# Merges of the small levels: column tiles of 32 and two halves with banks of their own

## The chip, the cores and the metric

The kernel runs as one program on the 8 cores of one Trainium2 chip. The metric is device time in microseconds (us) of the slowest core. Every core does the whole first layer of its batch element (two cores share one element) and its share of the layers after it.

## The reference, cut to what matters

The model has two pre-norm layers, each an attention and a feed-forward part. The change lies in the first attention, a gated delta rule over 16 heads and 512 tokens:

```
x = x + _L0_attn_ref(_layernorm(x), ...)   # the delta rule, where the change lies
x = x + _L0_ffn_ref(_layernorm(x), ...)    # 8 experts, one of them per token, and a shared one
x = x + _L1_attn_ref(_layernorm(x), ...)   # softmax attention with ALiBi
x = x + _L1_ffn_ref(_layernorm(x), ...)    # 16 experts, 4 per token, after an attention of its own

def step(S, inp):                          # one token of the delta rule, per head
    qt, kt, vt, gt, bt = inp
    S = S * jnp.exp(gt)[..., None]
    err = jnp.einsum('bhk,bhkv->bhv', kt, S)
    delta = bt[..., None] * (vt - err)
    S = S + kt[..., None] * delta[:, :, None, :]
    ot = jnp.einsum('bhk,bhkv->bhv', qt, S)
    return (S, ot)
```

The kernel doesn't step through tokens. It cuts the sequence into 4 chunks of 128 tokens. The corrections inside a chunk obey a triangular system of 128 x 128, whose inverse is built by merging: blocks of 1 token become blocks of 2, then 4, up to 128.

## The kernel before, in words

`delta_block` works through 4 groups of 4 heads. One head and one chunk make a **cell**, so a group has 16 cells (`CELLS`). Five engines run programs of their own and meet through semaphores; each executes its instructions in the order written. TensorE (PE) multiplies into PSUM banks, VectorE (DVE) and ScalarE (ACT) empty them, GpSimd (POOL) scales keys by decays, and SyncE (SP) issues the loads.

For each group PE's order is: gates and transposes (`gates`, `norm`, `turn_values`), then `diagonal`, `pairs(0)` and `pairs(1)`, then a loop over the five small levels l = 0 to 4 (`SMALL`), then the joins of blocks of 32 and 64 (`join_a`, `join_b`, `far_a`, `far_b`), then the scan over the four chunks. In the loop PE issues, for each level:

1. `merge_a(l)`: for each cell one matmul with the 128 x 128 block-diagonal matrix `Bd` as the weights and the inverse so far, `Tc` (128 x 32), as the moving operand, into `bankY`;
2. a **filler**: two `turn_values` for l < 2, else a `project` of the next group's weights (none in the last group);
3. `merge_b(l)` (for l > 0): for each cell one matmul with `R` (128 x 128) as the weights and `Ysb` (128 x 32) moving, into `bankD`;
4. `pairs(l + 2)`, which works in column tiles of 32 already: each cell takes four matmuls whose weights have 32 columns, one for each quarter of the output's partitions. At l = 3 stand `near_pairs` instead, and after the loop `far_pairs`.

`take_a` on DVE scales `bankY` into `Ysb`; `take_b` subtracts `bankD` from `Tc` and transposes 32 x 32 blocks of it into `Rc`; `spread_r` on ACT copies `Rc` into the diagonal of `R` by four copies, and `spread_b` makes `Bd` of `Bc` in the same way (two buffers). DVE has more in this loop: `scale_q(l + 3)`, `take_values` or `conv` (three taps) of the next group's projection, and `take_pairs(l + 2)`. POOL's `scale(k)` makes the scaled keys that `pairs(k)` reads; it waits for `pairs(k - 2)`, whose buffer it overwrites, and for the decay that SP's `load_decay(k)` brings into `dec[k % 2]`.

A PSUM bank is handed on through `Units`: a list of its uses in order, each with the semaphore that says when it was emptied. `free(x)` is what PE waits for before it writes, `full(x)` what a reader waits for. In the merges only banks Y and D are written; banks T and Z lie idle there (T and Z are used by `norm` before, and by the joins and the scan after).

The recorded line of nearly all of PE's matmuls is L907, that of the helper `mm`. An f32 matmul leaves two matmul records and two records of weight loads.

Of the kernel before, what the change touches and what calls it, by code (L numbers as in the profile page):

```python
# [6 lines left out]
P = 128  # L7
# [305 lines left out]
def delta_block(nc, X, XT, beta, ident, decay_dram, w, dw, gw):  # L313
# [13 lines left out]
    with ExitStack() as ctx:  # L327
# [77 lines left out]
        bv_ready, ktm_ready = sem("bv_ready"), sem("ktm_ready")  # L405
        diag_ready, pairs_ready, b_ready = sem("diag_ready"), sem("pairs_ready"), sem("b_ready")
        near_pairs_ready, far_pairs_ready = sem("near_pairs_ready"), sem("far_pairs_ready")
        y_ready, far_y_ready = sem("y_ready"), sem("far_y_ready")
        T_ready, R_ready = sem("T_ready"), sem("R_ready")
        aqk_spread, tm_spread, R_spread = sem("aqk_spread"), sem("tm_spread"), sem("R_spread")  # L410
        Bd_spread, R_cleared = sem("Bd_spread"), sem("R_cleared")
# [52 lines left out]
        def y_units():  # L464
            order = []
            for g in range(GROUPS):
                order += [(("gate", g, b), (gate_added, TPB * g + b + 1)) for b in range(1, TPB, 2)]
                order += [(("a", g, l), (y_ready, (SMALL + 1) * g + l + 1)) for l in range(SMALL + 1)]
                order += [(("far", g, h), (far_y_ready, 2 * g + h + 1)) for h in range(2)]
                order += [(("y", g, c), (R1_ready, (TPB - 1) * g + c)) for c in range(1, TPB)]  # L470
            return order

        def d_units():
            order = []
            for g in range(GROUPS):
                order += [(("gate", g, b), (gate_added, TPB * g + b + 1)) for b in range(0, TPB, 2)]
                order += [(("t", g, l), (T_ready, SMALL * g + l + 1)) for l in range(1, SMALL)]
                order += [(("join", g), (tm_joined, g + 1))]
                order += [(("o", g, c), (y_gated, TPB * g + c + 1)) for c in range(TPB)]
            return order  # L480

        def t_units():
            order = []
            for g in range(GROUPS):
                order += [(("norm", g, m), (squared, 2 * SLOTS * g + m + 1)) for m in range(0, 2 * SLOTS, 2)]
                order += [(("join", g), (r_joined, g + 1))]
                order += [(("far", g, h), (r_whole, 2 * g + h + 1)) for h in range(2)]
                order += [(("u", g, c), (U_ready, TPB * g + c + 1)) for c in range(TPB)]
            return order

        def z_units():

            def turn(g, c):
                return ("turn", g, c), (yT_ready, TPB * g + c + 1)

            order = []
            for g in range(GROUPS):
                if g:
                    order += [turn(g - 1, TPB - 1)]
                order += [(("norm", g, m), (squared, 2 * SLOTS * g + m + 1)) for m in range(1, 2 * SLOTS, 2)]  # L500
                order += [turn(g, c) for c in range(TPB - 1)]
            return order + [turn(GROUPS - 1, TPB - 1)]

# [28 lines left out]
        def cells(bank, n):  # L532
            return bank.rearrange("p (i n) -> p i n", n=n)
# [10 lines left out]

        def gate_units(b):
            return DU if b % 2 == 0 else YU

        def norm_units(m):
            return TU if m % 2 == 0 else ZU
# [152 lines left out]
        def _(act):  # L702
# [52 lines left out]
            def body(grp, more):  # L755
# [15 lines left out]
                def spread_b(l):  # L771
                    k = SMALL * grp + l
                    act.wait_ge(b_ready, k + 1)
                    if k >= 2:
                        act.wait_ge(*YU.full(("a", *divmod(k - 2, SMALL))))
                    for j in range(NEARS):
                        last = nc.scalar.activation(Bd[k % 2][near(j), :, near(j)], Bc[l][near(j), :, :], ACT.Copy)  # L777
                    last.then_inc(Bd_spread, 1)
# [59 lines left out]
                    last = nc.scalar.activation(Aqk[near(j), :, near(j)], Aqc[near(j), :, :], ACT.Copy)  # L838
                last.then_inc(aqk_spread, 1)
                take_far(0)  # L840
                act.wait_ge(T_ready, SMALL * (grp + 1))
                nc.scalar.activation(Tm[near(0), :, near(0)], Tc[near(0), :, :], ACT.Copy)
                nc.scalar.activation(Tm[near(1), :, near(1)], Tc[near(1), :, :], ACT.Copy).then_inc(tm_spread, 1)
                take_far(1)
# [59 lines left out]
        def _(pe):  # L904

            def mm(out, lhsT, rhs, first=True, last=True):
                return nc.tensor.matmul(out, lhsT, rhs, start=first, stop=last)  # L907
# [45 lines left out]
            def body(grp, more):  # L953
# [87 lines left out]

                def merge_a(l):

                    x = ("a", grp, l)
                    pe.wait_ge(Bd_spread, SMALL * grp + l + 1)
                    if l:
                        pe.wait_ge(T_ready, SMALL * grp + l)
                    pe.wait_ge(*YU.free(x))
                    for t in range(CELLS):
                        last = mm(bankY[:, t * NEAR:(t + 1) * NEAR], Bd[(SMALL * grp + l) % 2][:, t, :],  # L1050
                                  Tc[:, t, :] if l else near_eye[:, :])
                    last.then_inc(Y_written, 1)

                def merge_b(l):

                    pe.wait_ge(y_ready, (SMALL + 1) * grp + l + 1)
                    pe.wait_ge(R_spread, SMALL * grp + l)
                    pe.wait_ge(*DU.free(("t", grp, l)))
                    for t in range(CELLS):
                        last = mm(bankD[:, t * NEAR:(t + 1) * NEAR], R[:, t, :], Ysb[:, t, :])  # L1060
                    last.then_inc(D_written, 1)

                def join_a():

                    pe.wait_ge(near_pairs_ready, 2 * (grp + 1))
                    pe.wait_ge(T_ready, SMALL * (grp + 1))
                    pe.wait_ge(*YU.free(("a", grp, SMALL)))
                    for t in range(CELLS):
                        for j in (0, 2):
                            last = mm(bankY[near(j + 1), t * NEAR:(t + 1) * NEAR], B5[near(j), t, :], Tc[near(j), t, :])  # L1070
                    last.then_inc(Y_written, 1)

                def join_b():

                    pe.wait_ge(y_ready, (SMALL + 1) * (grp + 1))
                    pe.wait_ge(R_ready, SMALL * (grp + 1))
                    pe.wait_ge(*DU.free(("join", grp)))
                    for t in range(CELLS):
                        last = mm(bankD[near(1), t * NEAR:(t + 1) * NEAR], Rc[near(1), t, :], Ysb[near(1), t, :])
                    last.then_inc(D_written, 1)  # L1080
                    pe.wait_ge(*TU.free(("join", grp)))
                    for t in range(CELLS):
                        for j in (0, 2):
                            last = mm(bankT[near(j), t * NEAR:(t + 1) * NEAR], Ysb[near(j + 1), t, :],
                                      Rc[near(j + 1), t, :])
                    last.then_inc(T_written, 1)
# [154 lines left out]
        def _(dve):  # L1241
# [67 lines left out]
            def body(grp, more):  # L1309
# [54 lines left out]
                    nc.vector.copy_predicated(upper(Aqc[:, :, :], s), own.bitcast(I32), bank[:, 1]  # L1364
                                              ).then_inc(pairs_ready, 1)

                def take_a(l):

                    dve.wait_ge(*YU.full(("a", grp, l)))
                    nc.vector.tensor_tensor(Ysb[:, :, :], cells(bankY[:, :], NEAR),  # L1370
                                            cc[:, :].unsqueeze(2).broadcast_to([P, CELLS, NEAR]),
                                            ALU.mult).then_inc(y_ready, 1)

                def take_b(l):

                    s = 1 << l
                    t = Tc[:, :, :]
                    if l:
                        x = ("t", grp, l)
                        dve.wait_ge(*DU.full(x))  # L1380
                        nc.vector.tensor_tensor(lower(t, s), lower(t, s), lower(cells(bankD[:, :], NEAR), s),  # L1381
                                                ALU.subtract).then_inc(T_ready, 1)
                    else:
                        dve.wait_ge(y_ready, (SMALL + 1) * grp + 1)
                        nc.vector.tensor_tensor(t, near_eye[:, :].unsqueeze(1).broadcast_to([P, CELLS, NEAR]),
                                                Ysb[:, :, :], ALU.subtract).then_inc(T_ready, 1)
                    dve.wait_ge(T_ready, SMALL * grp + l + 1)
                    dve.wait_ge(R_spread, SMALL * grp + l)
                    nc.vector.transpose(flat(Rc[:, :, :]), flat(t)).then_inc(R_ready, 1)  # L1389

                if grp:
                    mean_squares(grp - 1, TPB - 1)
# [18 lines left out]
                take_pairs(1)  # L1411
                dve.wait_ge(norm_ready, 2 * grp + 1)
                for l in range(SMALL):
                    take_a(l)
                    take_b(l)
                    if l + 3 < LEVELS:
                        scale_q(l + 3)
                    if l < 2:
                        take_values(2 * l)
                        take_values(2 * l + 1)  # L1420
                    elif more:
                        conv(l - 2, grp + 1)
                    if l + 2 < SMALL:
                        take_pairs(l + 2)
                take_a(SMALL)
                if more:
                    conv(SLOTS - 1, grp + 1)
                for h in range(2):
# [1235 lines left out]
```

## Time and profile before

| what | value |
|---|---|
| time, median of 3 runs | 1211.16 us (1201.77 to 1223.2) |
| the profiled execution: time, span of the slowest core | 1202.78 us, 1201.0 us |
| spans of the 8 cores | 1179.8 to 1201.0 us |
| TensorE busy with matmuls, with weight loads | 1077.5 us (90%), 815.2 us (68%) |
| VectorE, ScalarE, GpSimd busy | 520.3, 469.3, 325.5 us |
| mean granted TensorE clock of that core | 0.828 of full |

All rows are of core 2, the slowest of the profiled execution. Times in rows count from the start of its span. The delta rule takes the span from about 14 us to about 717 us. The granted clock is either 0.50 of full (1.2 GHz) or 1.00 (2.4 GHz); values between are a mean over a stretch.

### The profile page before, as it was taken

Reading aid. Unit: us, or ns where it says so; the run is one execution under the profiler, and the core shown is the slowest. Engines: PE = TensorE matmul, PEld = TensorE weight load, DVE = VectorE, ACT = ScalarE, POOL = GpSimd, SP = SyncE. Lnnn points to the kernel's source line nnn. Section 1 sums busy time; section 2 is a strip of 40 time slices with the busy share of each in tenths; the row PEclk is TensorE's granted clock in tenths of the full one; section 3 lists DMA queues with packets and bytes.
Section 4 is the critical chain, followed back from the end, with each engine's and each line's share of the span. In section 5 each row is a group of like instructions: output and inputs, shape, how many; then the busy total and the mean of one; then the engine's idle time right before and its main releaser. Section 6 shows DMA issues by size and latency. Waiting matters only on the chain. (4 is left out here: it accounts for less than half of the span.)

```text
span 1201.0 us, 22360 instructions; the slowest of 8 cores (1179.8 to 1201.0 us)
## 1 busy us (share of the span) xinstructions
PE 1077.5 (90%) x9132; PEld 815.2 (68%) x9146; DVE 520.3 (43%) x1095; ACT 469.3 (39%) x1203; POOL 325.5 (27%) x191
## 2 busy tenths in 40 slices
PE   5779999979989699989799879998499899997998
PEld 3259886679866498866799765555355566665665
DVE  5843234733337432347321222324688423334433
ACT  2563254552445532545522432112388243333111
POOL 0457141464314451414733220002570000000000
PEclk8775568965689755689755888999799999999999
DMA  4273112152122511110411003140372004000332
GB/s 111 90 212 106 53 37 71 64 155 67 61 56 68 139 67 52 37 70 3 145 65 57 1 10 123 53 121 8 109 202 105 1 1 146 1 1 1 97 109 65
DMA packets 56053, 88.19 MB, mean 73 GB/s; under 512 B 6320, under 2 KB 25104, under 8 KB 55952
## 3 DMA queue, kind: packets, MB, share of 16 engines
q1 hardware_dynamic: 55680, 86.50, 23.0%
q8 instruction: 73, 1.20, 0.4%
q10 hardware_dynamic: 272, 0.26, 0.1%
q14 instruction: 28, 0.23, 0.1%
HBM read 82.56 MB, written 4.19 MB: 72 GB/s over the span
## 5 line engine op out<-in xcount | busy, mean ns | idle before, releaser
L640 POOL TENSOR_TENSOR KQ<-KT,dec 128x2048 f32<-128x2048 f32 x28 | 132.3, 4725 | 122.9 <-PE bankQ L907 77.1
L907 PE MATMUL bankP<-XT,W 128*128 128x512 f32 x192 | 114.0, 725 | 20.1 <-DVE VT L1260 11.3
L907 PEld LDWEIGHTS bankD<-Ysb,R 128*128 128x128 f32 x512 | 97.9, 295 | 11.5 <-issue 8.7
L907 PE MATMUL bankY<-Tc,Bd 128*128 128x32 f32 x512 | 101.0, 374 | 0.0
L907 PEld LDWEIGHTS bankY<-Tc,Bd 128*128 128x128 f32 x512 | 98.9, 300 | 1.1
L907 PE MATMUL bankD<-Ysb,R 128*128 128x32 f32 x512 | 96.3, 364 | 2.3 <-DVE Ysb L1370 2.3
L789 ACT ACTIVATE R<-Rc 32x256 f32<-32x256 f32 (+1 forms) x80 | 36.9, 462 | 156.1 <-DVE Rc L1389 155.3
L907 PE MATMUL bankQ<-KQ 128*32 128x32 f32 (+2 forms) x2944 | 76.1, 244 | 23.4 <-issue 21.6
L907 PEld LDWEIGHTS bankQ<-KQ 128*32 128x32 f32 (+1 forms) x2944 | 69.4, 153 | 27.9 <-issue 24.5
L907 PEld LDWEIGHTS bankP<-XT,W 128*128 128x128 f32 x192 | 39.6, 228 | 61.9 <-issue 30.3
L1711 PE MATMUL e_bank_d<-e_dn,e_hT 128*128 128x256 f32 (+1 forms) x288 | 77.1, 398 | 0.0
L1711 PEld LDWEIGHTS e_bank_d<-e_dn,e_hT 128*128 128x128 f32 (+1 forms) x288 | 50.0, 188 | 26.1 <-issue 21.6
L1750 ACT ACTIVATE e_sg<-e_bank_g 128x512 f32<-128x512 f32 (+1 forms) x36 | 17.6, 490 | 122.0 <-PE e_bank_g L1697 122.0
L1762 DVE TENSOR_TENSOR e_hT<-e_sg,e_bank_u 128x512 f32<-128x512 f32 (+2 forms) x54 | 27.1, 506 | 80.7 <-PE e_bank_u L1697 65.7
L1381 DVE TENSOR_TENSOR Tc<-Tc,bankD 128x256 f32<-128x256 f32 x16 | 6.7, 421 | 123.3 <-PE bankD L907 123.3
L668 POOL TENSOR_TENSOR yrs<-yms,mhalf 128x4 f32<-128x4 f32 x16 | 16.2, 1011 | 161.6 <-DVE yms L1281 161.6
L2092 ACT ACTIVATE c_s<-c_s,c_nmax 128x512 f32<-128x512 f32 x64 | 45.9, 717 | 34.0 <-DVE c_nmax L2160 33.8
L1370 DVE TENSOR_TENSOR Ysb<-bankY,cc 128x512 f32<-128x512 f32 x24 | 16.6, 691 | 97.6 <-PE bankY L907 97.6
L777 ACT ACTIVATE Bd<-Bc 32x512 f32<-32x512 f32 x80 | 50.1, 627 | 17.4 <-DVE Bc L1363 16.3
L1330 DVE TENSOR_TENSOR KQ<-QT,dec 128x1024 f32<-128x1024 f32 x28 | 46.7, 1669 | 15.7 <-DMA dec<-decay 15.2
L2160 DVE CUSTOM_DVE_ANT_0 c_s<-c_bank_s,c_table 128x512 f32<-128x512 f32 x64 | 43.6, 685 | 11.7 <-remote 9.0
L1951 POOL TENSOR_SCALAR c_table<-c_dist,c_slopes 128x896 f32<-128x896 f32 x16 | 41.2, 2586 | 20.1 <-DVE c_nmax L2160 20.1
(305 smaller groups left out, 2108.5 us busy)
## 6 DMA issues: line engine op xcount, KB each, us to landing
dec<-decay SPq DMA_DIRECT2D x144, 256.0 KB
e_gu<-in_L_ffn_gate_up SPq DMA_DIRECT2D x18, 368.0 KB, 3.1
e_gu<-in_L_ffn_gate_up SPq DMA_DIRECT2D x9, 512.0 KB, 3.9
e_dn<-in_L_ffn_down SPq DMA_DIRECT2D x36, 128.0 KB, 3.3
l_W<-in_L_ffn_kv_wT SPq DMA_DIRECT2D x8, 512.0 KB, 8.5
decay<-KQ SPq DMA_DIRECT2D x9, 256.0 KB, 2.0
W<-in_L_attn_Wv SPq DMA_DIRECT2D x4, 512.0 KB, 4.8
W<-in_L_attn_Wk SPq DMA_DIRECT2D x4, 512.0 KB, 6.1
```

What stands on the lines that cost most here:

```text
L640: nc.gpsimd.tensor_tensor(KQ[k % 2][:, 0, :], KT[:, :], d, ALU.mult).then_inc(scaled, 1)
L777: last = nc.scalar.activation(Bd[k % 2][near(j), :, near(j)], Bc[l][near(j), :, :], ACT.Copy)
L789: last = nc.scalar.activation(to, of, ACT.Copy)
L907: return nc.tensor.matmul(out, lhsT, rhs, start=first, stop=last)
L1330: nc.vector.tensor_tensor(up(KQ[k % 2][:, 1, :], s), up(QT[:, :], s), up(dec[:, k % 2, :], s), ALU.mult).then_inc(q_scaled, 1)
L1370: nc.vector.tensor_tensor(Ysb[:, :, :], cells(bankY[:, :], NEAR), cc[:, :].unsqueeze(2).broadcast_to([P, CELLS, NEAR]), ALU.mult).then_inc ...
L1711: last = nc.tensor.matmul(bank_d[n % 2][:, i, :], hT[e % 2][0:q, f, t * P:(t + 1) * P], dn[j][0:q, f, :], start=(f == 0), stop=(f == FC - 1))
L1750: nc.scalar.activation(sg[f][0:q, :], src, ACT.Silu).then_inc(silu_done, 1)
L1762: nc.vector.tensor_tensor(hT[e % 2][0:q, f, :], sg[f][0:q, :], bank_u[f][0:q, 0:tokens], ALU.mult).then_inc(h_ready, 1)
L1951: nc.gpsimd.tensor_scalar(table[:, h % TABLES, :], aw.dist[:, :], aw.slopes[:, h:h + 1], None, ALU.mult).then_inc(table_ready, 1)
L2092: nc.scalar.activation(s[u % R][:, :], s[u % R][:, :], ACT.Exp, scale=-1.0, bias=nmax[:, u % R:u % R + 1], accum_out=sums[:, g, it, a:a + ...
L2160: nc.vector.tensor_tensor_reduce(out=s[u % R][:, :], in0=bank_s[u % SB][:, :], in1=table[:, h % TABLES, off:off + T], scale=1.0, scalar=3. ...
```

## The change

Each merge's matmul of a cell with 128 weight columns becomes four matmuls with 32 weight columns each, which write the four quarters of the output's partitions, as `pairs` does. The 16 cells go in two halves of eight. The first half of `merge_a` writes bank Y and the second bank Z; the halves of `merge_b` write D and T. Each half has its own place in the banks' lists, its own wait on PE and its own emptying instruction on DVE, so `y_ready` and `T_ready` count twice per level, and the join's `Ysb` gets a semaphore of its own. The transposition into `Rc` stays whole and becomes `turn_blocks`. The diff's core:

```diff
-                order += [(("a", g, l), (y_ready, (SMALL + 1) * g + l + 1)) for l in range(SMALL + 1)]
+                order += [(("a", g, l, 0), (y_ready, 2 * (SMALL * g + l) + 1)) for l in range(SMALL)]
+                order += [(("join", g), (join_y_ready, g + 1))]
...
+                order += [(("t", g, l, 1), (T_ready, 2 * (SMALL * g + l) + 2)) for l in range(1, SMALL)]
...
+                order += [(("a", g, l, 1), (y_ready, 2 * (SMALL * g + l) + 2)) for l in range(SMALL)]
...
+        def product_units(h):
+            return (YU, DU) if h == 0 else (ZU, TU)
...
-                        act.wait_ge(*YU.full(("a", *divmod(k - 2, SMALL))))
+                        act.wait_ge(*ZU.full(("a", *divmod(k - 2, SMALL), 1)))
...
                 def merge_a(l):
-                    x = ("a", grp, l)
                     pe.wait_ge(Bd_spread, SMALL * grp + l + 1)
-                    if l:
-                        pe.wait_ge(T_ready, SMALL * grp + l)
-                    pe.wait_ge(*YU.free(x))
-                    for t in range(CELLS):
-                        last = mm(bankY[:, t * NEAR:(t + 1) * NEAR], Bd[(SMALL * grp + l) % 2][:, t, :],
-                                  Tc[:, t, :] if l else near_eye[:, :])
-                    last.then_inc(Y_written, 1)
+                    for h in range(2):
+                        x, units = ("a", grp, l, h), product_units(h)[0]
+                        if l:
+                            pe.wait_ge(T_ready, 2 * (SMALL * grp + l - 1) + h + 1)
+                        pe.wait_ge(*units.free(x))
+                        for i in range(EIGHT):
+                            t = EIGHT * h + i
+                            for j in range(NEARS):
+                                last = mm(units.tile(x)[near(j), i * NEAR:(i + 1) * NEAR],
+                                          Bd[(SMALL * grp + l) % 2][:, t, near(j)],
+                                          Tc[:, t, :] if l else near_eye[:, :])
+                        last.then_inc(units.written, 1)
                 def merge_b(l):
-                    for t in range(CELLS):
-                        last = mm(bankD[:, t * NEAR:(t + 1) * NEAR], R[:, t, :], Ysb[:, t, :])
...
+                        for i in range(EIGHT):
+                            t = EIGHT * h + i
+                            for j in range(NEARS):
+                                last = mm(units.tile(x)[near(j), i * NEAR:(i + 1) * NEAR], R[:, t, near(j)], Ysb[:, t, :])
+                        last.then_inc(units.written, 1)
...
                 for l in range(SMALL):
-                    take_a(l)
-                    take_b(l)
+                    for h in range(2):
+                        take_a(l, h)
+                    for h in range(2):
+                        take_b(l, h)
+                    turn_blocks(l)
...
-                take_a(SMALL)
+                take_join()
```

## Rows read from the trace of the kernel before

**Rows 1.** The page, parts 1 and 3: busy time and DMA queues

```profile
PE 1077.5 (90%) x9132; PEld 815.2 (68%) x9146; DVE 520.3 (43%) x1095; ACT 469.3 (39%) x1203; POOL 325.5 (27%) x191
...
q8 instruction: 73, 1.20, 0.4%
```

**Rows 2.** Stretches: length, engines' busy time (instructions), clock, DMA share, GB/s

```profile
85.50:171.10 85.60, 85.59 (x780) 78.23 (x780) 27.17 (x41) 26.53 (x51) 41.44 (x14) 0.52 0.23 78
254.10:327.30 73.20, 73.19 (x782) 66.42 (x784) 26.50 (x38) 26.59 (x51) 31.58 (x13) 0.62 0.25 81
416.60:502.20 85.60, 85.60 (x780) 78.23 (x780) 25.13 (x39) 26.50 (x51) 36.24 (x13) 0.52 0.18 63
584.70:659.90 75.20, 72.85 (x768) 71.28 (x768) 18.24 (x29) 23.68 (x46) 31.55 (x13) 0.55 0.21 75
...
398.40:416.60 18.20, 6.92 (x394) 6.16 (x393) 7.60 (x6) 8.88 (x40) 8.82 (x5) 0.76 0.65 169
571.40:584.70 13.30, 5.68 (x394) 4.93 (x393) 3.96 (x6) 8.92 (x40) 8.79 (x5) 0.90 0.57 157
```

**Rows 3.** Timeline of PE, merges of group 0: start, us, what, count of records

```profile
92.35 1.95 PE L981 MATMUL bankP<-ident,VT 128*128 128x128 f32 x8
94.23 1.94 PE L907 MATMUL bankQ<-KQ 128*32 128x32 f32 x128
96.10 7.04 PE L907 MATMUL bankY<-Tc,Bd 128*128 128x32 f32 x32
...
120.21 3.76 PE L907 MATMUL bankP<-XT,W 128*128 128x512 f32 x4
123.76 4.09 PE L907 MATMUL bankD<-Ysb,R 128*128 128x32 f32 x32
127.78 1.80 PE L907 MATMUL bankQ<-KQ 128*32 128x32 f32 x128
...
167.54 3.68 PE L907 MATMUL bankQ<-KQ 128*64 128x128 f32 x16
```

**Rows 4.** Timeline of PE ahead of group 1's merges; [idle before, releaser]

```profile
240.37 1.30 PE L907 MATMUL bankQ<-QT,KT 128*32 128x32 f32 x128
241.52 0.33 PE L907 MATMUL bankQ<-KQ 128*32 128x32 f32 x14
244.30 1.81 PE L907 MATMUL bankQ<-KQ 128*32 128x32 f32 x114 [2.46 <-issue]
246.05 1.12 PE L972 MATMUL bankT<-ident,QT 128*128 128x128 f32 x4
246.95 0.89 PE L972 MATMUL bankZ<-ident,QT 128*128 128x128 f32 x4
247.77 0.26 PE L907 MATMUL bankQ<-KQ 128*32 128x32 f32 x4
250.02 1.38 PE L907 MATMUL bankQ<-KQ 128*32 128x32 f32 x124 [2.00 <-issue]
```

**Rows 5.** Timeline of PE at the same place in groups 2 and 3

```profile
407.75 0.85 PE L907 MATMUL bankQ<-KQ 128*32 128x32 f32 x43 [7.27 <-issue]
...
414.80 0.97 PE L907 MATMUL bankQ<-KQ 128*32 128x32 f32 x53 [3.18 <-issue]
...
576.10 1.07 PE L907 MATMUL bankQ<-KQ 128*32 128x32 f32 x100 [2.51 <-issue]
...
580.13 1.14 PE L907 MATMUL bankQ<-KQ 128*32 128x32 f32 x110 [1.63 <-issue]
```

**Rows 6.** Groups by line, 82 to 190 us: busy, mean ns | idle before, releasers

```profile
L789 ACT ACTIVATE R<-Rc 32x256 f32<-32x256 f32 (+1 forms) x20 | 9.2, 462 | 37.5 <-DVE Rc L1389 37.3
...
L1370 DVE TENSOR_TENSOR Ysb<-bankY,cc 128x512 f32<-128x512 f32 x6 | 4.1, 691 | 20.6 <-PE bankY L907 20.6
...
L1389 DVE STREAM_TRANSPOSE Rc<-Tc 128x512 f32<-128x512 f32 x5 | 3.6, 712 | 0.2
...
L1381 DVE TENSOR_TENSOR Tc<-Tc,bankD 128x256 f32<-128x256 f32 x4 | 1.7, 421 | 33.6 <-PE bankD L907 33.6
```

More of the change, by code:

```diff
@@ L407, in delta_block @@
         near_pairs_ready, far_pairs_ready = sem("near_pairs_ready"), sem("far_pairs_ready")
-        y_ready, far_y_ready = sem("y_ready"), sem("far_y_ready")
+        y_ready, far_y_ready, join_y_ready = sem("y_ready"), sem("far_y_ready"), sem("join_y_ready")
         T_ready, R_ready = sem("T_ready"), sem("R_ready")
@@ L476, in d_units @@
                 order += [(("gate", g, b), (gate_added, TPB * g + b + 1)) for b in range(0, TPB, 2)]
-                order += [(("t", g, l), (T_ready, SMALL * g + l + 1)) for l in range(1, SMALL)]
+                order += [(("t", g, l, 0), (T_ready, 2 * (SMALL * g + l) + 1)) for l in range(1, SMALL)]
                 order += [(("join", g), (tm_joined, g + 1))]
@@ L546, in gate_units, with half, half_bank @@
             return DU if b % 2 == 0 else YU
+        def product_units(h):
+            return (YU, DU) if h == 0 else (ZU, TU)
+        def half(ap, h):
+            return ap[:, EIGHT * h:EIGHT * (h + 1), :]
+        def half_bank(bank):
+            return cells(bank[:, 0:EIGHT * NEAR], NEAR)
         def norm_units(m):
@@ L840, in body @@
                 take_far(0)
-                act.wait_ge(T_ready, SMALL * (grp + 1))
+                act.wait_ge(T_ready, 2 * SMALL * (grp + 1))
                 nc.scalar.activation(Tm[near(0), :, near(0)], Tc[near(0), :, :], ACT.Copy)
@@ L1054, in merge_b @@
                 def merge_b(l):
-                    pe.wait_ge(y_ready, (SMALL + 1) * grp + l + 1)
                     pe.wait_ge(R_spread, SMALL * grp + l)
-                    pe.wait_ge(*DU.free(("t", grp, l)))
-                    for t in range(CELLS):
-                        last = mm(bankD[:, t * NEAR:(t + 1) * NEAR], R[:, t, :], Ysb[:, t, :])
-                    last.then_inc(D_written, 1)
+                    for h in range(2):
+                        x, units = ("t", grp, l, h), product_units(h)[1]
+                        pe.wait_ge(y_ready, 2 * (SMALL * grp + l) + h + 1)
+                        pe.wait_ge(*units.free(x))
+                        for i in range(EIGHT):
[3 more added lines that the diff above has]
+                        last.then_inc(units.written, 1)
@@ L1063, in join_a @@
                 def join_a():
                     pe.wait_ge(near_pairs_ready, 2 * (grp + 1))
-                    pe.wait_ge(T_ready, SMALL * (grp + 1))
-                    pe.wait_ge(*YU.free(("a", grp, SMALL)))
+                    pe.wait_ge(T_ready, 2 * SMALL * (grp + 1))
+                    pe.wait_ge(*YU.free(("join", grp)))
                     for t in range(CELLS):
@@ L1073, in join_b @@
                 def join_b():
-                    pe.wait_ge(y_ready, (SMALL + 1) * (grp + 1))
+                    pe.wait_ge(join_y_ready, grp + 1)
                     pe.wait_ge(R_ready, SMALL * (grp + 1))
@@ L1365, in take_pairs, with take_a @@
                                               ).then_inc(pairs_ready, 1)
-                def take_a(l):
-                    dve.wait_ge(*YU.full(("a", grp, l)))
+                def take_a(l, h):
+                    x, units = ("a", grp, l, h), product_units(h)[0]
+                    dve.wait_ge(*units.full(x))
+                    nc.vector.tensor_tensor(half(Ysb, h), half_bank(units.tile(x)),
+                                            cc[:, EIGHT * h:EIGHT * (h + 1)].unsqueeze(2).broadcast_to([P, EIGHT, NEAR]),
+                                            ALU.mult).then_inc(y_ready, 1)
@@ new lines, in take_b @@
+                def take_b(l, h):
+                    s = 1 << l
+                    t = half(Tc, h)
+                    if l:
+                        x, units = ("t", grp, l, h), product_units(h)[1]
+                        dve.wait_ge(*units.full(x))
+                        nc.vector.tensor_tensor(lower(t, s), lower(t, s), lower(half_bank(units.tile(x)), s),
+                                                ALU.subtract).then_inc(T_ready, 1)
+                    else:
+                        dve.wait_ge(y_ready, 2 * SMALL * grp + h + 1)
+                        nc.vector.tensor_tensor(t, near_eye[:, :].unsqueeze(1).broadcast_to([P, EIGHT, NEAR]),
+                                                half(Ysb, h), ALU.subtract).then_inc(T_ready, 1)
@@ L1370, in take_a, with turn_blocks, take_join @@
+                def turn_blocks(l):
+                    dve.wait_ge(T_ready, 2 * (SMALL * grp + l + 1))
+                    dve.wait_ge(R_spread, SMALL * grp + l)
+                    nc.vector.transpose(flat(Rc[:, :, :]), flat(Tc[:, :, :])).then_inc(R_ready, 1)
+                def take_join():
+                    dve.wait_ge(*YU.full(("join", grp)))
                     nc.vector.tensor_tensor(Ysb[:, :, :], cells(bankY[:, :], NEAR),
                                             cc[:, :].unsqueeze(2).broadcast_to([P, CELLS, NEAR]),
-                                            ALU.mult).then_inc(y_ready, 1)
@@ L1374, in take_b @@
[L1374 to L1389, printed above, removed]
+                                            ALU.mult).then_inc(join_y_ready, 1)
@@ L1413, in body @@
                 for l in range(SMALL):
-                    take_a(l)
-                    take_b(l)
+                    for h in range(2):
+                        take_a(l, h)
+                    for h in range(2):
+                        take_b(l, h)
+                    turn_blocks(l)
                     if l + 3 < LEVELS:
```

## The prediction

> **What bounds the kernel now.** I read the page first: PE is busy for 90% of the span [rows 1], so I looked for the stretches in which the merges stand, and what PE does in them. The table by stretches has one from the first merge of each group to its `join_a` [rows 2]. These four last 85.60, 73.20, 85.60 and 75.20 us, 319.6 us together, and PE is busy in 317.2 of them. DVE, ACT and POOL are each busy for at most half. So PE's queue sets the time there, and the others wait for PE: DVE's idle time before both merge products ends with PE [rows 6].
>
> The timeline of PE then tells what a merge costs [rows 3]. It takes 7.04 us, or 6.85 from start to start (92.35 less the stretch's start at 85.50), for 32 records; one that follows a projection takes 4.09. The granted clock explains the two: it is 0.52 to 0.62 of full over these stretches [rows 2], mostly the lower level of 1.2 GHz, and higher for a while after a projection, the densest work here. Weight loads fill 78.23 of the 85.60 us: PE is loading 128 columns of weights to move 32. `pairs` beside it has 128 records, with weights of 32 columns, moving 32, and all 128 rows as in the merges. It takes 1.87 us from start to start (94.23 to 96.10). That is the form that the merges get.
>
> The third view is PE's timeline just ahead of the merges, where such records follow one another with little between [rows 4, 5]. There PE stops in the middle of `pairs` for 2.46 and 2.00 us, put down to "issue", with no engine named. Between the ends of these stops, at 244.30 and 250.02, lie 114 + 4 + 4 + 4 = 126 matmul records, and as many loads: 252 instructions. The page's DMA queue for instructions carries 73 packets of 16 KB, and PE has 18,278 instructions, 250 per packet [rows 1]. I read the stops as PE's code arriving late, one packet at a time: a packet cost 5.72 us there, 7.05 us in group 2 (407.75 to 414.80) and 4.03 us in group 3 (576.10 to 580.13), with the DMA engines 0.57 to 0.65 busy around the last two [rows 2].
>
> **The change, part by part.**
>
> *Removed and added on PE.* There are 36 merges (five `merge_a` and four `merge_b` per group). Each goes from 32 records to 128, thus 6.85 to 1.87 us at the lower clock. What a group does between merges is 85.60 - 8 x 6.85 - 4.02 = 26.8 us in group 0 (one merge, 123.76 to 127.78, ran fast). With nine merges of 1.87 that is 43.6 us if nothing else limits PE; in group 3, without three projections of 3.55 (120.21 to 123.76), 33.0. The four stretches would be 163.8 us, a gain of 155.8.
>
> *Code.* A merge becomes 128 matmuls and 128 loads, a packet of code. Nine merges and three `pairs` of a group are twelve packets; run time for each is 1.87 us, which is less than a packet cost in any stop that I have seen. The cost F of a packet in the merges is not shown, because there a packet lasts long enough now. Its ends are no cost at all (1.87, the run time) and 7.05. I take 4.0: the nearest row is 4.03, where the DMA engines were least busy of the two. In the merges they are 0.18 to 0.25 busy [rows 2], about 0.35 once the same bytes move in two thirds of the time. A packet that contains a filler takes the longer of F and run time: projection and merge 5.42 (three), near or far pairs and merge 1.87 + 3.56 = 5.43 (two; far pairs end with the stretch at 171.10). The first two fillers, 1.88 each with a merge of 1.87, give 3.75, below F. A group then takes 7 x 4.0 + 3 x 5.42 + 2 x 5.43 = 55.1 us, and group 3 10 x 4.0 + 2 x 5.43 = 50.9: 216.2 us in all. Gain 319.6 - 216.2 = **103.4 us**.
>
> The Trainium skill says in Runtime: NRT & Kernel Launch, section Instruction fetch mechanics, that code comes in 16 KiB blocks of 256 instructions, the next being fetched while the current one runs, and that this is hidden by the pace of issue. The size agrees with the rows; that it is hidden doesn't, by the 2.0 to 7.3 us above, and by that rule the sum would be the 155.8 us.
>
> *Halves.* Splitting an emptying costs a start more: two of 256 columns take 2 x 0.421 against 0.691 for one of 512 [rows 6], so 0.15 us, twice a level. DVE's 27.2 us become 28.5 of 55. In return the first half's emptying lies beside the second half's products. I cost both at nothing: the cover is PE's stretch. Without it, it would be 36 x 0.15 = 5.4 us.
>
> *The chain that was hidden.* After `merge_b` ends: half a subtraction (under 0.42), transposition 0.71, four copies into `R` at 0.46: 3.0 us [rows 6]. PE has `pairs` and the next `merge_a` meanwhile, 3.7 us without the fetch and 8 with it. Hidden, but with less room; if it showed in all 16 places at once it would cost at most 3.0 x 16 = 48 us.
>
> *Moved waits.* `spread_b`'s wait goes from Y's product to Z's second half, the same point of PE's order; ACT's queue behind it is unchanged. Banks Z and T were emptied by `norm` ahead of the merges and are next wanted by the joins and the scan, after them. POOL's scalings and SP's decay loads get the same waits earlier. POOL is busy for 31.6 to 41.4 us of a stretch [rows 2], which fits into 55. No price for these.
>
> **Sum.** 1202.8 - 103.4 = 1099.4 us against the profiled execution, whose time is close to the lowest of the three runs. Their median is 0.7% above it, so 1099.4 x 1.007 = **1107 us**.
>
> **Rivals.**
>
> A. *No fetch limit*: code arrives in time away from the busy DMA engines. For it: no stop inside the merges now. Against: nowhere there do two packets follow one another at this pace. 1202.8 - 155.8 = 1047, x 1.007 = **1054**.
>
> B. *Slower code*: the decay loads, squeezed together, hold the packets up as ahead of the merges. At F = 5.72, all twelve packets over their run times, 4 x 12 x 5.72 = 274.6 us, a gain of 45: **1166**. From there to no gain lies the rest of this case.
>
> C. *Slower than before*, the same queue carried on: from F = 319.6 / 48 = 6.66 us the stretches are longer than now. Group 2's 7.05 throughout gives 338.4, 18.8 more, **1230**; over 2% slower needs F above 7.2. Against it: in groups 1 and 3 the price was lower, and the stretches' DMA share is below half of that.
>
> D. *The tiles don't overlap*: the four quarter matmuls load one after another, four loads of 32 columns being one of 128. Merges stay at 6.85, and nothing changes: **1211**. `pairs` speaks against it, four to a cell in 1.87 / 16 = 0.12 us. In TensorE: Matmul & The Clock Gate, section Part 3, the Trainium skill says that a load overlaps matmuls in flight only if its row group differs. These tiles all use the same rows, so D would follow. The 128 loads of `pairs` in 1.87 us disagree.
>
> **How the numbers follow.** Chances: forecast (F from 3 to 5.72) 0.62, A 0.20, B 0.08, C 0.04, D 0.06. About 2% is what a measurement of this kernel can tell from no change; 2% faster is below 1187. The forecast and A are that, and most of B: faster 0.88. D, the end of B and the start of C lie within 2%: 0.09. Slower 0.03. The range goes from A with a little more, a clock at the upper level for part of the time, 1045, to the forecast's end at F = 5.72, 1166.
>
> **What would show it.** In the changed profile: merges of 128 records; PE idle by "issue" inside merges and `pairs` of the small levels, 2 us at a time and 250 instructions apart (under 0.5 us means A; 4 and more B); 27 more packets in the instruction queue; stretches near 55 us. DVE named before a merge would mean that the chain has come out. Merges of about 7 us mean D. The scan after the merges should be as long as now. I'd be wrong, too, if POOL's scaled keys were late and PE waited for `KQ`.

## The result and the profile after

The changed kernel takes 1135.42 us (median of 4 runs, 1132.15 to 1141.33), against 1207.42 for the kernel before (4 runs). The ratio is 0.942, 95% interval 0.936 to 0.949. I had forecast 1107, with a range of 1045 to 1166: the direction and the range hold, and the gain is 72 us, two thirds of what I expected. In some executions the cores of one die run at a lower granted clock and take longer; ratios leave these executions out, and rows are read on a core of an undisturbed die.

The stretches that the forecast was about, first merge to `join_a`, answer to [rows 2]. They are of core 1, the slowest of the profiled execution, whose span is 1134.4 us. Columns as there; the last line is the sum over the four stretches, then means.

```profile
83.60:146.40 62.80, 37.97 (x1668) 29.03 (x1656) 31.20 (x50) 24.90 (x47) 31.52 (x11) 0.69 0.32 110
228.00:289.25 61.25, 38.91 (x1644) 29.78 (x1645) 28.15 (x47) 24.69 (x47) 30.94 (x13) 0.72 0.29 98
371.50:433.85 62.35, 39.08 (x1665) 29.79 (x1656) 28.81 (x49) 25.41 (x49) 24.35 (x10) 0.64 0.31 100
520.20:578.80 58.60, 32.22 (x1634) 29.42 (x1635) 21.62 (x39) 24.03 (x46) 25.07 (x10) 0.62 0.27 92
sum 245.00, PE 148.18 PEld 118.01 DVE 109.78 ACT 99.03 POOL 111.88; mean PE 37.05 PEld 29.50 DVE 27.44 ACT 24.76 POOL 27.97
```

They went from 319.6 to 245.0 us, where I had 216.2. PE's busy time in them fell from 317.2 to 148.2 us, and PE, which was idle for 2.4 us there, is now idle for 96.8 us. The list of PE's waits over the whole kernel says for what (who waited for whom; us in total, times, longest), and the page shows the code that it needs:

```profile
PE bankQ L919 <- issue: 51.9, 23, 6.5
PE bankY L919 <- issue: 30.6, 12, 5.5
PE bankZ L919 <- issue: 16.9, 7, 4.5
...
PE bankT L919 <- issue: 10.7, 6, 3.5
PE bankD L919 <- issue: 9.6, 5, 3.4
```

```profile
PE 915.0 (81%) x12602; PEld 640.3 (56%) x12602; DVE 537.9 (47%) x1135; ACT 469.2 (41%) x1203; POOL 324.2 (29%) x191
...
q8 instruction: 100, 1.64, 0.7%
```

The reader is to see three things. "Issue" stands before every bank that merges or `pairs` write, 120 us in these five rows, where the kernel before had 21.6 in the same list, all at `pairs`. Inside the four stretches it is 96.5 us in 44 waits, as good as all of PE's idle time there, and no engine's name stands beside it. And there are 27 more packets of code than in [rows 1], for 6,912 more instructions of PE (twice 12,602 less 9,146): 256 per packet.

In the timeline of PE the stops stand where [rows 4, 5] had them, but now inside the merges, one packet apart. This is group 1:

```profile
237.91 0.57 PE L919 MATMUL bankY<-Tc,Bd 128*32 128x32 f32 x41 [3.88 <-issue]
...
244.96 0.72 PE L919 MATMUL bankD<-Ysb,R 128*32 128x32 f32 x50 [3.40 <-issue]
...
249.77 1.76 PE L919 MATMUL bankQ<-KQ 128*32 128x32 f32 x114 [3.03 <-issue]
...
253.93 0.91 PE L919 MATMUL bankY<-Tc,Bd 128*32 128x32 f32 x51 [2.23 <-issue]
```

From the first to the last of these starts pass 16.02 us for three packets, 5.34 each.

The packets of the instruction queue have times of their own in the trace, and they tie the stops to the code. Between these starts a packet moves from 242.72 to 243.66 us, from 246.50 to 248.37 and from 251.15 to 252.50, and PE goes on 1.30, 1.40 and 1.43 us after each. It is so throughout: each of the 42 stops of over 0.4 us in the four stretches ends 1.24 to 1.57 us after a packet has moved, and the next packet starts 1.0 us or more (up to 4.8) after PE went on.

Where no stop falls into it, a merge is as short as hoped: at a granted clock of 0.50 the first merge of group 3 takes 1.87 us (520.22 to 522.09), and here, at 1.00 (2.4 GHz) after a projection in group 0, one takes 1.21 us from 116.07 to 117.28:

```profile
116.07 0.76 PE L919 MATMUL bankD<-Ysb,R 128*32 128x32 f32 x64
116.68 0.75 PE L919 MATMUL bankT<-Ysb,R 128*32 128x32 f32 x64
117.28 0.48 PE L919 MATMUL bankQ<-KQ 128*32 128x32 f32 x35
```

The delta rule's last output product starts at 638.0 us, where it was at 715.6 before:

```profile
L919 PE MATMUL bankP<-wo,yT x128: 379/379/792, 186.7 to 638.0; 128*128 128x256 f32 x128
```

### The profile page after: what moved, and what is told of

The parts are those of the page before. It is cut to its first block and busy times, and to the rows that moved or that the text cites. A ratio compares the mean times of both kernels' runs of the same rounds, so it can differ in the third digit from the quotient of the medians.

```text
span 1134.4 us, 29358 instructions; the slowest of 8 cores (1115.5 to 1134.4 us)
## 1 busy us (share of the span) xinstructions
PE 915.0 (81%) x12602; PEld 640.3 (56%) x12602; DVE 537.9 (47%) x1135; ACT 469.2 (41%) x1203; POOL 324.2 (29%) x191
## 5 line engine op out<-in xcount | busy, mean ns | idle before, releaser
L919 PE MATMUL bankP<-XT,W 128*128 128x512 f32 x192 | 108.4, 694 | 20.5 <-DVE VT L1280 12.0
L919 PE MATMUL bankQ<-KQ 128*32 128x32 f32 (+2 forms) x2944 | 66.5, 227 | 52.9 <-issue 50.0
L919 PEld LDWEIGHTS bankQ<-KQ 128*32 128x32 f32 (+1 forms) x2944 | 59.1, 136 | 58.1 <-issue 54.4
L801 ACT ACTIVATE R<-Rc 32x256 f32<-32x256 f32 (+1 forms) x80 | 36.8, 460 | 96.8 <-DVE Rc L1413 96.0
L1784 ACT ACTIVATE e_sg<-e_bank_g 128x512 f32<-128x512 f32 (+1 forms) x36 | 17.6, 490 | 124.4 <-PE e_bank_g L1731 124.4
L1350 DVE TENSOR_TENSOR KQ<-QT,dec 128x1024 f32<-128x1024 f32 x28 | 53.8, 1923 | 19.5 <-DMA dec<-decay 19.1
L1280 DVE SCALAR_TENSOR_TENSOR VT<-bankP,cw,VT 128x511 f32<-128x511 f32 (+2 forms) x48 | 35.8, 746 | 19.9 <-ACT VT L722 18.7
L2055 PE MATMUL c_bank_t<-ident,c_s 128*128 128x128 f32 x256 | 42.0, 287 | 2.9 <-ACT c_pT L2119 2.7
L1280 DVE SCALAR_TENSOR_TENSOR QT<-bankP,cw,QT 128x511 f32<-128x511 f32 (+2 forms) x48 | 35.8, 748 | 11.4 <-ACT QT L722 10.2
L1280 DVE SCALAR_TENSOR_TENSOR KT<-bankP,cw,KT 128x511 f32<-128x511 f32 (+2 forms) x48 | 35.5, 747 | 4.6 <-ACT KT L722 3.5
L2047 PE MATMUL c_bank_s<-c_K,c_Q 128*128 128x512 bf16 x64 | 25.0, 398 | 15.1 <-DMA c_K<-qk_parts 15.1
```

What stands on the lines that cost most here:

```text
L801: last = nc.scalar.activation(to, of, ACT.Copy)
L1280: nc.vector.scalar_tensor_tensor(v, PU.tile(x)[:, 0:T - j], cw[:, k, SLOTS * g + b, TAPS - 1 - j:TAPS - j], v, ALU.mult, ALU.add).then_inc ...
L1350: nc.vector.tensor_tensor(up(KQ[k % 2][:, 1, :], s), up(QT[:, :], s), up(dec[:, k % 2, :], s), ALU.mult).then_inc(q_scaled, 1)
L2055: last = nc.tensor.transpose(bank_t[u % 2][:, j * P:(j + 1) * P], s[u % R][:, j * P:(j + 1) * P], ident[:, :])
```

## The experiments

The theory: column tiles make PE's run short, and PE's code, which arrives one packet at a time, takes part of the gain back. Rivals: the halves matter, or run time alone decides and the stops have nothing to do with the length of the code, or the price of a packet is fixed. All ratios are to the kernel before in the same group of runs, times in us are medians. The changed kernel, the first four experiments and the last three stand in three groups, so kernels are best compared by their ratios. The profile of the tiles of 64 is read on core 0, that of the mixture on core 3, the others on the slowest core.

**Halves without tiles.** The halves, banks and waits of the change, with 128 weight columns again:

```diff
-                            for j in range(NEARS):
-                                last = mm(units.tile(x)[near(j), i * NEAR:(i + 1) * NEAR], R[:, t, near(j)], Ysb[:, t, :])
+                            last = mm(units.tile(x)[:, i * NEAR:(i + 1) * NEAR], R[:, t, :], Ysb[:, t, :])
```

(and the same in `merge_a`). Expected:

> The halves with their banks and waits, but each merge's matmul with 128 weight columns, as before the change. Theory (the tiles give the gain, PE's code arriving late takes half of it back): PE loads weights all the time again, the four stretches stay at 310 to 325 us, 1190 to 1215 us, ratio to the kernel before 0.99 to 1.01. Rival (the halves' overlap of products and emptying gives a good part): 1150 to 1180 us, ratio below 0.98.

Measured: ratio 0.999 (0.993 to 1.006), 1211.79 us. The sum over the four stretches:

```profile
sum 319.30, PE 317.84 PEld 294.73 DVE 104.39 ACT 102.50 POOL 134.08; mean PE 79.46 PEld 73.68 DVE 26.10 ACT 25.62 POOL 33.52
```

319.3 us and a busy PE, as before. A merge now stands as two halves of 3.4 us in the timeline, and emptying the first beside the second wins nothing, because PE had other work in that time anyway.

**Tiles without halves.** The kernel before with four tiles per cell, in banks Y and D:

```diff
-                        last = mm(bankD[:, t * NEAR:(t + 1) * NEAR], R[:, t, :], Ysb[:, t, :])
+                        for j in range(NEARS):
+                            last = mm(bankD[near(j), t * NEAR:(t + 1) * NEAR], R[:, t, near(j)], Ysb[:, t, :])
```

(and the same in `merge_a`). Expected:

> Column tiles of 32, but whole merges in banks Y and D, with the waits of before. The code is as long as the changed kernel's. Theory: the same time as the changed kernel, 1125 to 1150 us, ratio 0.93 to 0.955, PE idle by issue for 110 to 130 us in all. Rival (halves matter): 1160 us or more, with DVE named before the merges.

Measured: ratio 0.942 (0.933 to 0.950), 1147.86 us; PE idle by issue for 108 us, just under what I had written. The whole gain is the tiles', within what the ratios can tell; PE's waits name DVE before bank D for 3.2 us in all, and the kernel before has 3.1 of them. What the halves won is small: 2.3 of these 3.1 us stand in group 3, where no filler stands between the merges, and the changed kernel has none there.

**Two tiles of 64.**

```diff
-                            for j in range(NEARS):
-                                last = mm(units.tile(x)[near(j), i * NEAR:(i + 1) * NEAR], R[:, t, near(j)], Ysb[:, t, :])
+                            for of in (LOWER, UPPER):
+                                last = mm(units.tile(x)[of, i * NEAR:(i + 1) * NEAR], R[:, t, of], Ysb[:, t, :])
```

(and the same in `merge_a`). Expected:

> The changed kernel with two tiles of 64 weight columns for each cell instead of four of 32: a merge is half a packet of code, but a longer run, 3.4 us at the lower clock and about 2 at the upper. Theory (code arriving late): the idle time by issue falls from 121 us to 50 to 80 us, run time grows by 30 to 50, and the sum wins: 1090 to 1120 us, ratio 0.90 to 0.93. Rival (run time of the weight loads decides, the stops are something that code length doesn't change): idle by issue stays at 110 us or more and the time is 1160 to 1190 us.

Measured: ratio 0.902 (0.894 to 0.910), 1098.1 us, 37 us below the changed kernel by the medians and 0.040 of the time of before by the ratios. Core 0, sum of the four stretches, and a merge from its timeline:

```profile
sum 193.10, PE 165.74 PEld 143.86 DVE 101.98 ACT 98.45 POOL 96.26; mean PE 41.43 PEld 35.96 DVE 25.50 ACT 24.61 POOL 24.07
```

```profile
86.53 1.92 PE L919 MATMUL bankY<-near_eye,Bd 128*64 128x32 f32 x32 [2.44 <-ACT Bd L789]
88.26 1.90 PE L919 MATMUL bankZ<-near_eye,Bd 128*64 128x32 f32 x32
...
116.09 1.10 PE L919 MATMUL bankT<-Ysb,R 128*64 128x32 f32 x32
```

PE is busy for 17.6 us more than with tiles of 32, less than the 30 to 50 that I expected; a half merge takes 1.73 us at the lower clock (86.53 to 88.26) and 1.03 at the upper (116.09 to 117.12). It is idle for 27.4 us instead of 96.8, 3.4 of them for POOL's scaled keys in group 0. Idle time by issue is 43 us in all, even below the 50 to 80 that I wrote. With wider tiles, so a longer run and half the code, the sum is smaller: run time alone doesn't decide.

**Thin decay loads.** The changed kernel with

```diff
-                        sp.dma_start(dec[:, k % 2, b * T:(b + 1) * T], src).then_inc(dec_loaded[k % 2], 16)
+                        some = T if k < 3 else 32
+                        sp.dma_start(dec[:, k % 2, b * T:b * T + some], src[:, :, 0:some]
+                                     ).then_inc(dec_loaded[k % 2], 16)
```

This kernel leaves out most of the decays of the levels from 3 on. Expected:

> The changed kernel with the decay loads for levels 3 and up cut to 32 of 512 columns (they stay as many, and the decays beyond are stale), so that the DMA engines are nearly free in the merges. Theory (the price of a packet, 4.9 us where I took 4.0, has the decay loads in it): a packet falls to 3.6 to 4.2 us there, 1095 to 1115 us. Rival (a packet's price is fixed, whatever the other DMA traffic): 1130 to 1142 us, as the changed kernel.

Measured: ratio 0.907 (0.897 to 0.917), 1102.66 us, 33 below the changed kernel by the medians and 0.035 of the time of before by the ratios. The stretch of group 1 and the sum, and the same stops as in the changed kernel above:

```profile
227.40:274.90 47.50, 34.96 (x1644) 27.79 (x1644) 26.30 (x47) 25.07 (x48) 28.24 (x12) 0.80 0.06 12
...
sum 197.70, PE 136.14 PEld 110.30 DVE 106.19 ACT 100.15 POOL 111.00; mean PE 34.03 PEld 27.57 DVE 26.55 ACT 25.04 POOL 27.75
```

```profile
235.18 0.57 PE L921 MATMUL bankY<-Tc,Bd 128*32 128x32 f32 x41 [1.97 <-issue]
...
239.25 0.65 PE L921 MATMUL bankD<-Ysb,R 128*32 128x32 f32 x50 [0.27 <-issue]
...
243.20 1.76 PE L921 MATMUL bankQ<-KQ 128*32 128x32 f32 x114 [2.53 <-issue]
...
246.78 0.91 PE L921 MATMUL bankY<-Tc,Bd 128*32 128x32 f32 x51 [1.65 <-issue]
```

PE stops at the very same instructions (41, 50, 114 and 51 records follow, in both), with the DMA engines 0.06 busy instead of 0.29. The three packets take 11.60 us, 3.87 each instead of 5.34. So the stops are the arrival of code over DMA engines that it shares with the loads, and about a quarter of a packet's price here was the decay loads. The packets' own times show where: here they start 1.33, 1.11 and 1.30 us after PE went on, in the changed kernel 4.81, 1.54 and 1.38. The rest stays with the engines nearly free: the start, a move of 0.9 to 1.4 us, and 1.3 to 1.5 us from its end to PE's going on. Of the 47.3 us that the four stretches lose, 35.3 are idle time of PE; the other 12.0 are run time, at a granted clock of 0.70 to 0.80 instead of 0.62 to 0.72.

**Extra code.** Does the length of the code cost by itself? Ahead of each merge stand 32 idle products, in the tiles of 64 and in the halves with 128 columns:

```diff
+                def pad(bank):
+                    for i in range(EIGHT, CELLS):
+                        for j in range(NEARS):
+                            mm(bank[near(j), i * NEAR:(i + 1) * NEAR], near_eye[:, :], near_eye[:, :])
...
+                        if h == 0:
+                            pad(units.tile(x))
```

Expected, of the one and of the other:

> The tiles of 64, and ahead of each merge's first half 32 extra matmuls of the small identity with itself, in column tiles of 32, into a part of the bank that nobody reads: 128 more instructions per merge, which so takes a whole packet of code like the changed kernel's, for little run time (64 records, 0.6 to 0.9 us by the rate of the diagonal products). Theory (code length costs by itself): stops come back, idle by issue rises from 47 us to 85 to 110, and the time grows by 45 to 65 us to 1143 to 1165. Rival (only the extra products' run time counts): idle by issue stays at 40 to 55 us and the time grows by 22 to 34 us to 1120 to 1132.

> The same extra matmuls ahead of each merge in the kernel with halves and 128 weight columns, where a merge with them is three quarters of a packet but runs for 7 to 8 us. Theory: the code's arrival lies beside the run, no new stops (idle by issue stays at 20 to 30 us), and the time grows by the run time alone, 22 to 34 us, to 1225 to 1245 us. If the extra matmuls cost much more than that here, they are dear in themselves, and pad64 says nothing about code.

Measured: in the tiles of 64, ratio 0.946 (0.931 to 0.961), 1146.24 us, 48 more than without. In the halves with 128 columns, 1.006 (0.999 to 1.014), 1218.18 us, 6 more than without, where I had expected 22 to 34; the two ratios' intervals overlap. The sums, the tiles of 64 first:

```profile
sum 253.50, PE 201.28 PEld 175.66 DVE 104.57 ACT 102.25 POOL 105.56; mean PE 50.32 PEld 43.92 DVE 26.14 ACT 25.56 POOL 26.39
```

```profile
sum 335.60, PE 328.26 PEld 297.95 DVE 100.18 ACT 103.22 POOL 130.45; mean PE 82.06 PEld 74.49 DVE 25.04 ACT 25.80 POOL 32.61
```

The same instructions cost 60.4 us of the stretches in one kernel (253.5 - 193.1) and 16.3 in the other (335.6 - 319.3). In the tiles of 64 PE is busy for 35.5 us more and idle for 24.9 more (52.2 instead of 27.4); idle by issue over the whole kernel goes from 43 to 74 us, not to the 85 to 110 that I expected. In the other kernel PE is busy for 10.4 us more and idle for 5.9. So length of code costs by itself where a packet's run is short, but less than I had it: the run that comes with the code takes the greater part. With them the tiles of 64 have as many instructions and packets as the changed kernel (12,602 matmul records, 100 packets), and they are back beside it, 0.946 against 0.942.

**Whole merges, tiles of 64.** As the tiles of 64, without halves:

```diff
-                        for j in range(NEARS):
-                            last = mm(bankD[near(j), t * NEAR:(t + 1) * NEAR], R[:, t, near(j)], Ysb[:, t, :])
+                        for of in (LOWER, UPPER):
+                            last = mm(bankD[of, t * NEAR:(t + 1) * NEAR], R[:, t, of], Ysb[:, t, :])
```

(against the tiles without halves, and the same in `merge_a`). Expected:

> Tiles of 64 columns with whole merges in banks Y and D, the waits of before. Theory (halves are worth nothing): the same as the tiles of 64 with halves, 1090 to 1110 us. Rival (with fewer stops the halves' overlap begins to count): 1112 us or more, with DVE named before the merges.

Measured: ratio 0.907 (0.891 to 0.923), 1096.26 us, the same as with halves. One row of the waits, 3.1 us in the kernel before, begins to show what the halves are for, but it is small:

```profile
PE bankD L907 <- DVE Ysb L1372: 7.0, 8, 1.0
```

**A mixture.** Tiles of 64 in `merge_a`, of 32 in `merge_b` (only `merge_a`'s lines of the tiles of 64 are taken). Expected:

> The changed kernel with tiles of 64 in merge_a and of 32 in merge_b: half a packet of code more per level than with 64 in both, and a shorter run. Theory: code still costs more than it saves in run time, between the two: 1100 to 1122 us. Rival (with stops down to half, run time decides): 1075 to 1095 us, faster than 64 in both.

Measured: ratio 0.926 (0.915 to 0.936), 1118.78 us, between the two. Core 3, sum of the stretches:

```profile
sum 213.00, PE 161.00 PEld 134.67 DVE 106.49 ACT 97.89 POOL 100.81; mean PE 40.25 PEld 33.67 DVE 26.62 ACT 24.47 POOL 25.20
```

PE is busy for 4.7 us less than with 64 in both (161.0 against 165.7) and idle for 24.6 us more (52.0 against 27.4). Half a packet more per level costs five times what its shorter run wins, each kernel at its own granted clock (0.69 to 0.80 here).

## Why the prediction was right, and where a term was off

*What bounds.* PE's queue set the time, and it still does, but for 96.8 us of the stretches it is its code that is late. No other engine came out: in PE's waits neither DVE's emptying nor the scaled keys show inside the merges; 2.9 us of scaled keys stand at one `pairs` ahead of them (1.9 before). The hidden chain stayed hidden, and the moved waits don't show.

*Run time of the merges.* The tiles do overlap (rival D falls): 1.87 us at the lower clock was the right row to take, and a merge measures just that. The run in all was cheaper than my sum, 148.2 us against 163.8: I priced nearly everything at the lower clock, and the granted clock in the stretches is 0.62 to 0.72 instead of the 0.52 to 0.62 of [rows 2].

*Price of a packet.* This is the term that was mis-sized, and it is the reason for 1135 instead of 1107. I took F = 4.0, from the stop with the less busy DMA engines in [rows 5], arguing that in the merges they would be less busy still. They were, 0.27 to 0.32. Yet my own sum, solved for the measured 245.0 us, gives F = (245.0 - 92.2) / 31 = 4.9, and the stops shown take 5.34. The thin loads say where the argument failed: with the DMA engines 0.06 busy a packet still takes 3.87 there. So 4.0 is about the price of a packet with hardly any other traffic, and a mean share of 0.3 says little about a packet that meets a burst, as the one at 242.72 us. In the balance PE is idle for 44 us more than I had (96.8 against 216.2 - 163.8 = 52.4) and busy for 16 less. That the second error took back a third of the first is luck.

*Rivals.* A, no fetch limit, falls with the stops: in the three packets shown PE ran for 3.65, 1.78 and 1.93 us and then waited for 3.40, 3.03 and 2.23. The Trainium skill says in Runtime: NRT & Kernel Launch, section Instruction fetch mechanics, that crossing from one block of code to the next is mostly hidden by the pace of issue; this trace doesn't agree, by the same waits. B and C would need 5.72 and 6.66 us as a mean over all 48 packets; single ones reached 7.05 (237.91 to 244.96), but by the same count the mean was 245.0 / 48 = 5.1.

*Halves at nothing.* Right to within what was measured: without tiles 0.999, with tiles of 32 0.942 either way, with tiles of 64 0.902 and 0.907.

*What was to be seen.* Merges of 128 records, stops one packet apart, 27 packets more, about 2 us at a time (96.5 us in 44 waits, 2.2 each, the longest 5.5): all there. The stretches gained 74.6 us and the delta rule's end came 77.6 earlier, but the span of the slowest core only 66.6 (1201.0 to 1134.4). Most of the difference lies in the choice of cores. The last output product starts at 693.5 to 715.6 us on the 8 cores of before and at 629.4 to 642.3 after, 66.2 us earlier on the mean; core 2, on which the forecast was worked out, was the latest of before. What comes after it takes 485.4 to 492.5 us before and 486.1 to 496.4 after.

## What to carry to other kernels

When a matmul is cut into smaller tiles to save weight loads, count its instructions as well as its run: the price here was some 4 to 5 us for each 256 instructions of PE, and a stretch was about as long as the larger of price and run, packet by packet. The best tile was then not the smallest one: 64 columns beat 32 by 0.040 of the time of before (0.902 against 0.942), with a run that is longer. Idle time of PE that the trace puts down to "issue", at equal distances in instructions, is the sign to look for before such a change, and the times of the instruction queue's packets confirm it.

## What the runs showed that I had not expected

The granted clock rose while PE had less to do. In the stretches PE was busy all the time at 0.52 to 0.62 of full before, and busy for 60% of the time at 0.62 to 0.72 after. With thin loads, the page by stretches has 0.70 to 0.80, with tiles of 64 0.68 to 0.84 on core 0. With idle products beside merges of 128 columns it is 0.56 to 0.66, where those merges alone had 0.52 to 0.56, and PE's busy time grew by only 10.4 us there, against 35.5 in the tiles of 64. That the higher clock made these products so cheap fits, but no run here shows it apart, and what raised the clock stays open.
